# Eight-core Flamingo block: groups 0 and 1 in one strip, scores for four heads at once, two pairs of spare products out, the order of two engines changed

## The chip, the cores and the metric

The kernel runs on all eight cores of one Trainium2 chip. Each core computes one of the eight sequences of the batch by itself; nothing is exchanged. The metric is the device time in microseconds of the slowest core. TensorE (PE) multiplies matrices, VectorE (DVE), ScalarE (ACT) and GpSimd (POOL) do the rest, SyncE (SP) issues most DMAs.

## What is computed

Two layers on x (112 tokens of 256 features per core), each a gated attention part and a gated feed-forward part. The change lies in the first attention:

```python
x = x + tanh(g_xattn[0]) * L0_xattn(layernorm(x), ctx)
x = x + tanh(g_ffn[0])   * L0_ffn(layernorm(x))       # 16 experts, 4 chosen, and a shared one
x = x + tanh(g_xattn[1]) * L1_xattn(layernorm(x), ctx, lens)
x = x + tanh(g_ffn[1])   * L1_ffn(layernorm(x))       # ternary weights, 8-bit activations
# L0_xattn: 16 heads of 16 features, 375 context keys + 112 own keys
q, k, v = split(x @ w_qkv.T)
k, v = concat(ctx_k, k), concat(ctx_v, v)
attn = softmax(q * 16**-0.5 @ k.T)
out = (attn @ v) @ w_proj.T + b_proj
```

## The kernel before

The four engines and SP each run an order written out by hand and meet at counting semaphores; every engine works its own list strictly in that order.

The 16 heads are four groups (`g` 0 to 3) of four heads. A head has a strip of 32 partitions, 16 rows for each of two groups; a pair of groups shares one projection (`heads_of`, L530), one tile of keys and one load of context keys (`keys[:, pair, :]`). Before, groups 0 and 2 make pair 0 and groups 1 and 3 make pair 1.

For each group the steps are:

- `scores` (L547): queries times all 487 keys into banks 0 to 3, a bank for each head. A unit is half a group (two heads, two of the four strips); unit 2g + h waits until the maximum of unit 2g + h - 2 has freed its banks. The matmuls of an f32 operand are two records each.
- `row_max` (VectorE, L829): the negated maximum of each row, for the two heads of a unit, into `nm`.
- `nm_t` (L554): a transpose of the group's maxima, after both units; `shift` (VectorE, L835) adds them to the queries.
- `scores_t` (L562): turned scores, keys in partitions, with the shift inside, into banks 4 to 7, from `turned_keys`, which POOL makes once for each group (`turned`, L327).
- `exp_heads` (ScalarE, L404): the exponentials of two heads (two banks) for each instruction; `scores_t` of the next group waits for them.
- `values` (L571): probabilities times values in four chunks of keys, with a column of ones for the sums; `sums_out` copies the result (VectorE, L841, for group 0; ScalarE, L410, for groups 1 to 3); `denominators` (L578) spreads the sums over the partitions; `inverse_of` (L846) and `divided` (L360 on POOL, L879 on VectorE) divide; `project` (L582) adds the group to the output; the residual update `xs` (L889) ends the attention.

Beside it: `own_v` (L537) projects the own values; `keep_warm` (L589) issues spare products of ones that nobody reads; VectorE's scan (L871), three POOL instructions (L352 to L354), an accumulating copy on ScalarE (L440) and `bound` on POOL (L365) find the patch ends for the second layer. ScalarE waits for POOL's three ahead of L440, and `sums_out(3)` follows L440 in its order.

Of the kernel before, what the change touches and what calls it, by code (L numbers as in the profile page):

```python
# [28 lines left out]
KEYS = S + T  # L29
# [14 lines left out]
(WARM_FIRST, WARM_X0, WARM_S, WARM_X1, WARM_GATE, WARM_LAST, WARM_X2, WARM_WIN, WARM_X3, WARM_W1,  # L44
 WARM_H, WARM_W2) = (10, 3, 2, 2, 2, 1, 2, 2, 8, 2, 14, 1)
# [22 lines left out]
def build_program():  # L68
# [24 lines left out]
    with ExitStack() as stack:  # L93
# [8 lines left out]
        def bank(i):  # L102
            return PS[:, i, :]
# [186 lines left out]
        def _(pool):  # L290
# [34 lines left out]
            def turned(group):  # L325

                g.tensor_scalar(turned_keys[:, group, :], keys[:, group % 2, :], mask[group // 2], one_row[group // 2],  # L327
                                ALU.mult, ALU.add).then_inc(s["tk_pool"], 1)
# [4 lines left out]
            turned(0)  # L333
            pool.wait_ge(in_k[1], 16)
            pool.wait_ge(s["kq_act"], 1)
            turned(1)
# [50 lines left out]
        def _(act):  # L387
# [8 lines left out]
            def query_out(g, at):  # L396

                a.activation(queries[:, g, :], bank(at)[:, T:2 * T], ACT.Copy, scale=mask[g // 2])\
                    .then_inc(s["kq_act"], 1)

            def exp_heads(g, h):

                act.wait_ge(s["st_pe"], 5 if g == 2 else 2 * g + 2 - h - (g == 3))
                a.activation(probsT[0:CH, g, 2 * h:2 * h + 2, :], PS[0:CH, 4 + 2 * h:6 + 2 * h, 0:4 * T], ACT.Exp,  # L404
                             scale=DH ** -0.5).then_inc(s["exp_act"], 1)

            def sums_out(g):

                act.wait_ge(s["av_pe"], g + 1)
                a.activation(sums[:, g, :], bank(value_bank(g))[:, 0:T], ACT.Copy).then_inc(s["sums_act"], 1)  # L410
# [4 lines left out]
            a.activation(tg[:, :], cst[:, C_G:C_G + 4], ACT.Tanh).then_inc(s["tanh_g"], 1)  # L415
            act.wait_ge(s["kq_pe"], 2)
            a.activation(keys[:, 1, S:KEYS], bank(6)[:, 0:T], ACT.Copy).then_inc(s["kq_act"], 1)
            act.wait_ge(s["kq_pe"], 3)
            query_out(1, 4)
            query_out(3, 4)  # L420
            act.wait_ge(s["kq_dve"], 2)
            query_out(2, 5)
# [12 lines left out]
            exp_heads(3, 1)  # L435
            exp_heads(3, 0)
            sums_out(1)
            sums_out(2)
# [77 lines left out]
        def _(pe):  # L516
# [9 lines left out]
            def heads_of(pair, which, at):  # L526

                for k in range(2):
                    column = (which * 2 + k) * 128
                    last = mm(bank(at)[:, which * T:(which + 1) * T], wqk[:, pair, column:column + 128],  # L530
                              xT[:, k * T:(k + 1) * T], start=k == 0, stop=k == 1)
                return last
# [7 lines left out]
            def scores(unit):  # L540

                g, h = divmod(unit, 2)
                if unit >= 2:
                    pe.wait_ge(s["max_dve"], unit - 1)
                for j in (2 * h, 2 * h + 1):
                    strip = slice(STRIP * j, STRIP * (j + 1))
                    last = mm(bank(j)[0:T, 0:KEYS], queries[strip, g, :], keys[strip, g % 2, 0:KEYS],  # L547
                              start=True, stop=True)
                last.then_inc(s["s_pe"], 1)
# [36 lines left out]
            def keep_warm(count, to):  # L586

                for _ in range(count):
                    mm(bank(to), onesb[:, 0:128], onesb[:, :], start=True, stop=True)  # L589
# [11 lines left out]
            pe.wait_ge(in_qk[1], 16)  # L601
            heads_of(1, 0, 6).then_inc(s["kq_pe"], 1)
# [3 lines left out]
            scores(1)  # L606
            heads_of(1, 1, 4).then_inc(s["kq_pe"], 1)
            own_v()
            pe.wait_ge(s["kq_act"], 2)
            pe.wait_ge(in_k[1], 16)  # L610
            scores(2)
            pe.wait_ge(s["kq_act"], 4)
            nm_t(0)
            scores(3)

            pe.wait_ge(s["max_dve"], 3)
            keep_warm(WARM_S, 0)
# [5 lines left out]
            scores(5)  # L623
            scores_t(0, (0, 1))
# [3 lines left out]
            pe.wait_ge(s["max_dve"], 5)  # L628
            keep_warm(WARM_S, 0)
# [24 lines left out]
            pe.wait_ge(s["exp_act"], 5)  # L654
            scores_t(3, (2, 3))
            pe.wait_ge(s["exp_act"], 6)
            scores_t(3, (0, 1))
# [3 lines left out]
            pe.wait_ge(s["exp_act"], 8)  # L661
            values(3, (0, 1))
            pe.wait_ge(s["sums_act"], 2)
            denominators(2)
            values(3, (2, 3))
# [133 lines left out]
        def _(dve):  # L799
# [24 lines left out]
            def row_max(unit):  # L824

                g, h = divmod(unit, 2)
                row = DH if g < 2 else 0
                dve.wait_ge(s["s_pe"], unit + 1)
                v.tensor_reduce(nm[0:T, g, 2 * h:2 * h + 2, row], PS[0:T, 2 * h:2 * h + 2, 0:KEYS], AX.X, ALU.max,  # L829
                                negate=True).then_inc(s["max_dve"], 1)  # L830
# [28 lines left out]
            row_max(2)  # L859
            dve.wait_ge(s["kq_dve"], 2)  # L860
            shift(0)
            row_max(3)
            row_max(4)
            dve.wait_ge(s["kq_act"], 4)
            shift(1)
            row_max(5)
            row_max(6)
            shift(2)
            row_max(7)
            dve.wait_ge(in_lens, 16)  # L870
            v.tensor_tensor_scan(ends[0:T, 0, :], ones[0:T, 0:1].broadcast_to([T, S]), lens[0:T, :], 0.0, ALU.mult,  # L871
                                 ALU.add).then_inc(s["totals_dve"], 1)
            sums_out(0)
            shift(3)
# [293 lines left out]
```

## Time and profile before

| | us |
|---|---|
| runs (three) | 81.65, 81.68, 82.42 |
| median | 81.68 |
| profiled execution, device time | 81.83 |
| its spans, first to last instruction, eight cores | 78.9 to 79.9 |
| span of its slowest core, core 3 | 79.9 |

The profile shows one execution. Times in rows count from the first instruction of the core. A row of the instructions in order of time has the start, the time that the run of like instructions took, the engine, the line, the operation, what is written and read, how many instructions are merged (x2), and in brackets the idle time of the engine before them with what ended it. "issue" in the chain of waits is time that nothing in the profile explains, as a semaphore's way from one engine to another.

### The profile page before, as it was taken

The page shows a single profiled execution, that of the slowest core. Times are in us where ns is not written, and L with a number is a line of the kernel's source. Part 1 is how long each engine was busy: PE and PEld are TensorE (multiplying, and loading weights), DVE is VectorE, ACT ScalarE, POOL GpSimd, SP SyncE. Part 2 cuts the span into 40 slices and gives each one's busy share as a digit, 9 for nine tenths or more (in the row PEclk, how much of TensorE's full clock was granted, in tenths as well). Part 3 has the DMA queues.
Part 4 walks back from the last instruction along what each step waited for, and adds up shares of the span by engine and source line. Part 5 has one row for each costly group of instructions (what it writes and reads, how often), then busy time and mean ns, then how long its engine had stood idle before and what let it go on. Part 6 is the DMA issues. An engine that isn't in the chain of part 4 may idle for free.

```text
span 79.7 us, 1931 instructions; the slowest of 8 cores (78.9 to 79.9 us)
## 1 busy us (share of the span) xinstructions
PE 68.5 (86%) x613; PEld 49.2 (62%) x613; DVE 49.4 (62%) x125; ACT 36.8 (46%) x68; POOL 18.0 (23%) x42
## 2 busy tenths in 40 slices
PE   0995899979999889768899999999999989699650
PEld 0322753367788666426799998899999535253430
DVE  3134248967794048453878698817895677599750
ACT  0710114056827841792535536936794822524720
POOL 5136799002109921542000000000000003300000
PEclk9999999999999999999999999999999999999999
DMA  0879899976989699897199999989400000000002
GB/s 0 164 177 297 232 290 187 239 151 47 225 279 279 173 304 286 212 310 230 68 283 218 308 285 301 238 338 228 183 4 0 0 0 0 0 8 0 0 0 58
DMA packets 5387, 13.15 MB, mean 165 GB/s; under 512 B 785, under 2 KB 1634, under 8 KB 5378
## 3 DMA queue, kind: packets, MB, share of 16 engines
q1 hardware_dynamic: 5090, 12.71, 60.0%
q10 hardware_dynamic: 288, 0.33, 1.6%
q8 instruction: 5, 0.08, 0.4%
q14 instruction: 4, 0.03, 0.2%
HBM read 12.92 MB, written 0.11 MB: 163 GB/s over the span
## 4 chain that ended last, share of the span: by engine, by line
PE 57%; DVE 19%; issue 9%; POOL 5%; DMA 4%; ACT 2%; DVEq 1%; POOLq 0%; ACTq 0%
PE banks L714 20%; PE banks L725 10%; PE banks L547 5%; DVE nm L829 4%; DMA xs<-x 4%; PE banks L589 3%; PE banks L562 2%; PE banks L530 2%; PE banks L582 2%; POOL ends L352 2%; PE banks L578 2%; POOL ends L353 2%; PE banks L786 1%; PE banks L766 1%; PE banks L571 1%
## 5 line engine op out<-in xcount | busy, mean ns | idle before, releaser
L589 PE MATMUL banks<-onesb 128*128 128x512 bf16 x51 | 15.0, 423 | 2.0 <-POOL keys L307 1.9
L714 PE MATMUL banks<-xT,ffn_sb 128*128 128x112 f32 x128 | 15.7, 276 | 0.0
L714 PEld LDWEIGHTS banks<-xT,ffn_sb 128*128 128x128 f32 x128 | 15.3, 192 | 0.3
L829 DVE TENSOR_REDUCE nm<-banks 112x2 f32<-112x974 f32 x8 | 9.3, 1170 | 2.3 <-PE banks L547 2.2
L404 ACT ACTIVATE probsT<-banks 125x896 f32<-125x896 f32 x8 | 7.1, 917 | 7.3 <-PE banks L562 7.3
L589 PEld LDWEIGHTS banks<-onesb 128*128 128x128 bf16 x51 | 5.2, 106 | 7.9 <-issue 5.0
L725 PE MATMUL banks<-ffn_sb,hT 128*112 128x256 f32 x36 | 9.4, 383 | 0.2 <-issue 0.2
L943 DVE SCALAR_TENSOR_TENSOR xs<-banks,gsg,xs 112x256 f32<-112x256 f32 x16 | 7.7, 480 | 1.0 <-PE banks L725 0.2
L547 PE MATMUL banks<-keys,queries 32*112 32x487 f32 x32 | 7.3, 604 | 0.4 <-DVE queries L855 0.4
L380 POOL TENSOR_TENSOR rs<-rsum,cst_sb 112x1 f32<-112x1 f32 x1 | 0.6, 605 | 29.4 <-DVE u L1026 29.4
L562 PE MATMUL banks<-shifted,turned_keys 32*125 32x112 f32 x128 | 7.0, 277 | 0.0
L479 ACT ACTIVATE silu<-banks 128x224 f32<-128x224 f32 x8 | 2.9, 357 | 8.4 <-PE banks L714 8.4
L725 PEld LDWEIGHTS banks<-ffn_sb,hT 128*112 128x112 f32 x36 | 5.7, 177 | 1.5 <-issue 0.8
L562 PEld LDWEIGHTS banks<-shifted,turned_keys 32*125 32x125 f32 x128 | 6.2, 183 | 0.3 <-issue 0.2
L846 DVE RECIPROCAL inverse<-banks 128x112 f32<-128x112 f32 x4 | 3.4, 858 | 4.2 <-PE banks L578 4.1
L471 ACT ACTIVATE w_sb<-w_sb,magic,wsc 128x1024 f32<-128x1024 f32 x4 | 4.9, 1235 | 0.6 <-DVE wsc L930 0.6
L921 DVE TENSOR_TENSOR hT<-banks,silu 128x224 f32<-128x224 f32 x8 | 3.1, 385 | 3.4 <-ACT silu L479 3.1
L394 ACT ACT_TABLE_LOAD x3 | 3.8, 1283 | 2.1 <-POOL keys L307 2.0
L571 PE MATMUL banks<-probsT,vst 125*32 125x112 f32 (+1 forms) x128 | 4.1, 263 | 0.1
L571 PEld LDWEIGHTS banks<-probsT,vst 125*32 125x32 f32 (+1 forms) x128 | 2.9, 110 | 0.6 <-issue 0.2
L547 PEld LDWEIGHTS banks<-keys,queries 32*112 32x112 f32 x32 | 2.0, 170 | 1.9 <-issue 1.7
L457 ACT ACTIVATE w1q<-w_sb 128x1024 bf16<-128x1024 f32 x2 | 2.1, 1048 | 2.4 <-DMA w_sb<-w 2.4
(170 smaller groups left out, 101.7 us busy)
## 6 DMA issues: line engine op xcount, KB each, us to landing
ffn_sb<-ffn SPq DMA_DIRECT2D x9, 512.0 KB, 5.3
ffn_sb<-ffn SPq DMA_DIRECT2D x9, 256.0 KB, 5.5
w_sb<-w SPq DMA_DIRECT2D x4, 512.0 KB, 7.8
rows_sb<-rows SPq DMA_DIRECT2D x1, 784.0 KB, 8.4
vraw<-vctx SPq DMA_DIRECT2D x1, 384.0 KB, 8.5
keys<-kctx SPq DMA_DIRECT2D x2, 187.5 KB, 5.8
win_sb<-win SPq DMA_DIRECT2D x1, 257.0 KB, 5.3
wqk_sb<-wqk ACTq DMA_DIRECT2D x1, 256.0 KB, 5.6
```

The costliest lines, as they stand in the source:

```text
L394: a.activation(warm[:, :], ones[:, 0:1], function)
L404: a.activation(probsT[0:CH, g, 2 * h:2 * h + 2, :], PS[0:CH, 4 + 2 * h:6 + 2 * h, 0:4 * T], ACT.Exp, scale=DH ** -0.5).then_inc(s["exp_act ...
L471: a.activation(w_[:, cols], w_[:, cols], ACT.Identity, bias=magic[:, :], scale=wsc[:, 1, k:k + 1])\
L547: last = mm(bank(j)[0:T, 0:KEYS], queries[strip, g, :], keys[strip, g % 2, 0:KEYS], start=True, stop=True)
L562: last = mm(bank(4 + j)[0:CH, c * T:(c + 1) * T], turned_keys[strip, g, c * CH:(c + 1) * CH], shifted[strip, g, :], start=True, stop=True)
L571: last = mm(bank(value_bank(g))[STRIP * j:STRIP * (j + 1), 0:T], vst[0:n_keys, c, g * GH + j, :], probsT[0:n_keys, g, j, c * T:(c + 1) * T ...
L589: mm(bank(to), onesb[:, 0:128], onesb[:, :], start=True, stop=True)
L714: last = mm(bank(b % 3)[:, i * T:(i + 1) * T], ffn[:, b, at:at + HID], from_[:, k * T:(k + 1) * T], start=k == 0, stop=k == 1)
L725: mine = mm(down_bank(b, e)[0:T, 0:D], hT[:, b % 2, e * T:(e + 1) * T], ffn[:, b, 1024 + e * D:1024 + (e + 1) * D], start=not shared or e ...
L829: v.tensor_reduce(nm[0:T, g, 2 * h:2 * h + 2, row], PS[0:T, 2 * h:2 * h + 2, 0:KEYS], AX.X, ALU.max, negate=True).then_inc(s["max_dve"], 1)
L846: v.reciprocal(inverse[:, g * T:(g + 1) * T], bank(value_bank(g))[:, T:2 * T]).then_inc(s["rec_dve"], 1)
L943: v.scalar_tensor_tensor(out=xs[0:T, :], in0=down_bank(b, e)[0:T, 0:D], scalar=weight, in1=xs[0:T, :], op0=ALU.mult, op1=ALU.add, accum_ou ...
```

## The change

The groups of a pair are now 0 and 1, and 2 and 3: the host orders weights and context keys in that way, and strip rows, masks and rows of the maxima follow. `queries` of group 1 come from the first projection, and both halves of the second pair's projection run together after `scores(1)`. On TensorE `nm_t(0)` stands ahead of `scores(2)`, which runs together with `scores(3)`; both pairs of spare products (`WARM_S`) between the scores go; the last group's turned scores run for four heads at once. The last group's exponentials (`exp_last`) take half the chunks of all four heads each, where they took all the chunks of two heads. ScalarE copies `sums_out(1)` ahead of them. VectorE makes `shift(0)` ahead of the third maximum, and the scan last, behind `sums_out(0)` and `shift(3)`.

```diff
@@ -41,8 +41,8 @@
...
 QB, Q_EPS = 127.0, 1e-5
-(WARM_FIRST, WARM_X0, WARM_S, WARM_X1, WARM_GATE, WARM_LAST, WARM_X2, WARM_WIN, WARM_X3, WARM_W1,
- WARM_H, WARM_W2) = (10, 3, 2, 2, 2, 1, 2, 2, 8, 2, 14, 1)
+(WARM_FIRST, WARM_X0, WARM_X1, WARM_GATE, WARM_LAST, WARM_X2, WARM_WIN, WARM_X3, WARM_W1,
+ WARM_H, WARM_W2) = (10, 3, 2, 2, 1, 2, 2, 8, 2, 14, 1)
 H_PIECES = ((0, 512), (512, 768), (768, H4))
@@ -324,16 +324,16 @@
...
-                g.tensor_scalar(turned_keys[:, group, :], keys[:, group % 2, :], mask[group // 2], one_row[group // 2],
+                g.tensor_scalar(turned_keys[:, group, :], keys[:, group // 2, :], mask[group % 2], one_row[group % 2],
                                 ALU.mult, ALU.add).then_inc(s["tk_pool"], 1)
...
             turned(0)
+            turned(1)
             pool.wait_ge(in_k[1], 16)
-            pool.wait_ge(s["kq_act"], 1)
-            turned(1)
+            pool.wait_ge(s["kq_act"], 2)
             turned(2)
@@ -395,14 +395,21 @@
...
-                a.activation(queries[:, g, :], bank(at)[:, T:2 * T], ACT.Copy, scale=mask[g // 2])\
+                a.activation(queries[:, g, :], bank(at)[:, T:2 * T], ACT.Copy, scale=mask[g % 2])\
                     .then_inc(s["kq_act"], 1)
...
-                act.wait_ge(s["st_pe"], 5 if g == 2 else 2 * g + 2 - h - (g == 3))
+                act.wait_ge(s["st_pe"], 5 if g == 2 else 2 * g + 2 - h)
                 a.activation(probsT[0:CH, g, 2 * h:2 * h + 2, :], PS[0:CH, 4 + 2 * h:6 + 2 * h, 0:4 * T], ACT.Exp,
                              scale=DH ** -0.5).then_inc(s["exp_act"], 1)
+
+            def exp_last(half):
+
+                act.wait_ge(s["st_pe"], 6)
+                cols = slice(half * 2 * T, (half + 1) * 2 * T)
+                a.activation(probsT[0:CH, NG - 1, :, cols], PS[0:CH, 4:8, cols], ACT.Exp, scale=DH ** -0.5)\
+                    .then_inc(s["exp_act"], 1)
@@ -413,13 +420,12 @@
...
             a.activation(tg[:, :], cst[:, C_G:C_G + 4], ACT.Tanh).then_inc(s["tanh_g"], 1)
+            act.wait_ge(s["kq_dve"], 2)
+            query_out(1, 5)
             act.wait_ge(s["kq_pe"], 2)
-            a.activation(keys[:, 1, S:KEYS], bank(6)[:, 0:T], ACT.Copy).then_inc(s["kq_act"], 1)
-            act.wait_ge(s["kq_pe"], 3)
-            query_out(1, 4)
+            a.activation(keys[:, 1, S:KEYS], bank(4)[:, 0:T], ACT.Copy).then_inc(s["kq_act"], 1)
+            query_out(2, 4)
             query_out(3, 4)
-            act.wait_ge(s["kq_dve"], 2)
-            query_out(2, 5)
             act.wait_ge(s["v_pe"], 1)
@@ -432,9 +438,9 @@
...
             exp_heads(2, 0)
-            exp_heads(3, 1)
-            exp_heads(3, 0)
             sums_out(1)
+            exp_last(0)
+            exp_last(1)
             sums_out(2)
@@ -544,7 +550,7 @@
...
                     strip = slice(STRIP * j, STRIP * (j + 1))
-                    last = mm(bank(j)[0:T, 0:KEYS], queries[strip, g, :], keys[strip, g % 2, 0:KEYS],
+                    last = mm(bank(j)[0:T, 0:KEYS], queries[strip, g, :], keys[strip, g // 2, 0:KEYS],
                               start=True, stop=True)
@@ -598,35 +604,31 @@
...
             heads_of(0, 1, 5).then_inc(s["kq_pe"], 1)
-            pe.wait_ge(in_qk[1], 16)
-            heads_of(1, 0, 6).then_inc(s["kq_pe"], 1)
             pe.wait_ge(in_k[0], 16)
...
             scores(1)
+            pe.wait_ge(in_qk[1], 16)
+            heads_of(1, 0, 4)
             heads_of(1, 1, 4).then_inc(s["kq_pe"], 1)
             own_v()
-            pe.wait_ge(s["kq_act"], 2)
+            nm_t(0)
+            pe.wait_ge(s["kq_act"], 1)
+            scores(2)
+            scores(3)
             pe.wait_ge(in_k[1], 16)
-            scores(2)
-            pe.wait_ge(s["kq_act"], 4)
-            nm_t(0)
-            scores(3)
-
-            pe.wait_ge(s["max_dve"], 3)
-            keep_warm(WARM_S, 0)
+            pe.wait_ge(s["kq_act"], 3)
             scores(4)
...
             scores(5)
+            pe.wait_ge(s["kq_act"], 4)
             scores_t(0, (0, 1))
...
-            pe.wait_ge(s["max_dve"], 5)
-            keep_warm(WARM_S, 0)
             scores(6)
@@ -651,17 +653,16 @@
...
             pe.wait_ge(s["shift_dve"], 4)
-            pe.wait_ge(s["exp_act"], 5)
-            scores_t(3, (2, 3))
             pe.wait_ge(s["exp_act"], 6)
-            scores_t(3, (0, 1))
+            scores_t(3, (2, 3, 0, 1))
             values(2, (0, 1, 2, 3))
...
             denominators(1)
-            pe.wait_ge(s["exp_act"], 8)
+            pe.wait_ge(s["exp_act"], 7)
             values(3, (0, 1))
...
             denominators(2)
+            pe.wait_ge(s["exp_act"], 8)
             values(3, (2, 3))
@@ -824,7 +825,7 @@
...
                 g, h = divmod(unit, 2)
-                row = DH if g < 2 else 0
+                row = 0 if g % 2 else DH
                 dve.wait_ge(s["s_pe"], unit + 1)
@@ -856,22 +857,23 @@
...
             row_max(1)
-            row_max(2)
             dve.wait_ge(s["kq_dve"], 2)
             shift(0)
+            row_max(2)
             row_max(3)
             row_max(4)
-            dve.wait_ge(s["kq_act"], 4)
+            dve.wait_ge(s["kq_act"], 1)
             shift(1)
...
             row_max(6)
+            dve.wait_ge(s["kq_act"], 4)
             shift(2)
             row_max(7)
+            sums_out(0)
+            shift(3)
             dve.wait_ge(in_lens, 16)
...
                                  ALU.add).then_inc(s["totals_dve"], 1)
-            sums_out(0)
-            shift(3)
             def divided(g):
@@ -1108,7 +1110,7 @@
...
-        groups = w.reshape(128, 2, NG, GH, DH)[:, :, pair::2]
+        groups = w.reshape(128, 2, NG, GH, DH)[:, :, 2 * pair:2 * pair + 2]
         return groups.transpose(0, 1, 3, 2, 4).reshape(128, -1)
@@ -1159,7 +1161,7 @@
...
             **shared, "x": own(np.asarray(x)[c]),
-            "kctx": own(ctx[:, :D].T.reshape(2, 2, GH, DH, S).transpose(2, 0, 3, 1, 4).reshape(128, 2, S)),
+            "kctx": own(ctx[:, :D].T.reshape(2, 2, GH, DH, S).transpose(2, 1, 3, 0, 4).reshape(128, 2, S)),
...
             "patches": own(ctx[:T]), "lens": own(np.asarray(mask_BxS2_if0)[c:c + 1])})
```

## Rows read from the trace of the kernel before

**Rows 1.** Cores: span and mean granted clock of the slowest core.

```profile
core 3: 79.9 us, clock 0.994
```

**Rows 2.** Page, groups by line: form, count, busy us, mean ns, idle before, releaser.

```profile
L404 ACT ACTIVATE probsT<-banks 125x896 f32<-125x896 f32 x8 | 7.1, 917 | 7.3 <-PE banks L562 7.3
```

**Rows 3.** Chain of waits in order of time: start us, us, what.

```profile
15.10 0.59 PE banks L589 x2
...
18.42 0.43 PE banks L589 x2
...
26.90 1.00 POOL ends L354
...
28.05 0.28 ACT sums L410
```

**Rows 4.** VectorE in order of time, 11 to 25 us.

```profile
11.26 2.25 DVE L829 TENSOR_REDUCE nm<-banks 112x2 f32<-112x974 f32 x2 [1.33 <-PE banks L547]
13.78 1.17 DVE L829 TENSOR_REDUCE nm<-banks 112x2 f32<-112x974 f32 x1 [0.27 <-PE banks L547]
...
18.52 0.27 DVE L835 TENSOR_TENSOR shifted<-banks,queries 128x112 f32<-128x112 f32 x1 [0.54 <-PE banks L554]
...
23.00 0.93 DVE L871 TENSOR_TENSOR_SCAN ends<-ones,lens_sb 112x375 f32<-112x375 f32 x1
...
24.07 0.28 DVE L835 TENSOR_TENSOR shifted<-banks,queries 128x112 f32<-128x112 f32 x1
```

**Rows 5.** TensorE in order of time, 10 to 30 us.

```profile
10.07 1.09 PE L547 MATMUL banks<-keys,queries 32*112 32x487 f32 x8 [0.39 <-DVE queries L855]
...
12.60 1.07 PE L547 MATMUL banks<-keys,queries 32*112 32x487 f32 x4
13.65 0.29 PE L554 MATMUL banks<-cst_sb,nm 112*128 112x112 f32 x1
13.87 1.07 PE L547 MATMUL banks<-keys,queries 32*112 32x487 f32 x4
...
15.62 0.66 PE L547 MATMUL banks<-keys,queries 32*112 32x487 f32 x2
...
18.94 0.58 PE L562 MATMUL banks<-shifted,turned_keys 32*125 32x112 f32 x6
...
22.58 1.14 PE L562 MATMUL banks<-shifted,turned_keys 32*125 32x112 f32 x32
...
28.47 0.45 PE L578 MATMUL banks<-sums,cst_sb 128*128 128x112 f32 x2 [0.69 <-ACT sums L410]
28.84 0.59 PE L571 MATMUL banks<-probsT,vst 125*32 125x112 f32 x16
...
29.77 0.59 PE L571 MATMUL banks<-probsT,vst 125*32 125x112 f32 x16
```

**Rows 6.** ScalarE in order of time, 23 to 31 us.

```profile
23.84 1.73 ACT L404 ACTIVATE probsT<-banks 125x896 f32<-125x896 f32 x2 [1.55 <-PE banks L562]
26.44 1.73 ACT L404 ACTIVATE probsT<-banks 125x896 f32<-125x896 f32 x2 [0.87 <-PE banks L562]
...
28.34 0.54 ACT L440 ACTIVATE ends<-ends 112x375 f32<-112x375 f32 x1
28.74 0.23 ACT L440 ACTIVATION_READ_ACCUMULATOR ends<-ends 112x1 f32 x1
30.49 0.26 ACT L410 ACTIVATE sums<-banks 128x112 f32<-128x112 f32 x1 [1.52 <-PE banks L571]
```

**Rows 7.** Windows: start:end, length, busy (instructions) by engine, PEclk, DMA share, GB/s.

```profile
34.00:37.00 3.00, 2.01 (x12) 0.93 (x10) 1.73 (x6) 2.95 (x5) 1.60 (x4) 1.00 0.88 284
...
76.00:80.00 4.00, 0.94 (x9) 0.66 (x7) 0.92 (x3) 0.40 (x1) 0.00 (x0) 0.86 0.10 29
```

**Rows 8.** TensorE in order of time, spare products at the start and near the end.

```profile
1.87 4.42 PE L589 MATMUL banks<-onesb 128*128 128x512 bf16 x10 [1.87 <-POOL keys L307]
...
66.54 1.89 PE L589 MATMUL banks<-onesb 128*128 128x512 bf16 x8
```

## The prediction, made blind

> **What bounds the kernel now.** I read the spans of the cores first, then the groups by line and the chain of waits of the slowest core, and then the instructions in order of time on VectorE, TensorE and ScalarE from 9 to 34 us. Core 3 is the slowest, with 79.9 us [rows 1]; the profiled execution took 81.83, so 1.9 us lie around the span, and the median of the runs, 81.68, lies 0.15 below it. What the sum below adds I add to the median.
>
> The groups say that ScalarE's eight exponentials were busy for 7.1 us and stood 7.3 for turned scores [rows 2]: in the attention TensorE and VectorE hand work to each other, and ScalarE follows. In order of time that is a loop: a row maximum frees two banks, the next scores go into them, and turned scores stand behind these on TensorE. The first maxima run back to back (two in 2.25 us, so 1.08 apart) [rows 4]; later ones wait for scores.
>
> The chain of waits has one link that the code does not bear out. It goes from the POOL work on `ends` to the copy of the sums at 28.05 [rows 3]. That copy (`sums_out(1)`) does not wait for POOL: it stands in ScalarE's order right behind the last exponential. Two exponentials fill 1.73 us and one lasts 0.917 [rows 2, 6], so the second starts 0.82 after the first, at 27.26, and the copy follows 0.79 later. POOL was done at 27.90 by chance at the same moment; the wait for it belongs to the accumulating copy at 28.34, one instruction on. So `ends` is not on the path yet, and the scan that feeds it can be moved until its slack is gone.
>
> **Front: the second group's scores.** Before, `scores(2)` started at 12.60, as soon as the first maximum had freed its banks, and its maximum at 13.78, 1.18 later [rows 4, 5]. After, `nm_t(0)` stands ahead of it on TensorE. That waits for the second maximum, done at 11.26 + 2.25 = 13.51, and starts at 13.65 as before; scores follow it by 0.22 (13.65 to 13.87) [rows 5]. Four heads take no longer than two: eight records 1.09, four records 1.07 [rows 5]. So `scores(2)` and `scores(3)` run at 13.87, and the third maximum starts at 13.87 + 1.18 = 15.05 where it was at 13.78: 1.27 later. TensorE does save a pass of 1.07, but in front of an engine that waits for VectorE anyway. `shift(0)` falls into the new hole on VectorE (13.5 to 15.05), so nothing is late through it.
>
> **Front: the spare products.** Before, the third maximum ended at 13.78 + 1.17 = 14.95, the first pair of spare products came at 15.10 and `scores(4)` at 15.62 [rows 3 to 5]: the pair costs 0.52. After, `scores(4)` starts 0.15 behind the maximum: 15.05 + 1.17 + 0.15 = 16.37. That is 15.62 + 0.75. Everything behind it on TensorE, `scores_t(0, (2, 3))` first, moves by 0.75 too, and so the exponential, `nm_t(1)`, `shift(1)` and `scores_t(1)`.
> The second pair, at 18.42 in the chain [rows 3], gives nothing back. `scores_t(1)` stands behind it at 18.94, but that is 0.42 behind the start of `shift(1)` at 18.52 [rows 4, 5], so it is the shift that lets it go, and the shift is 0.75 late. Bounds of this term: 0 as I take it, −0.52 if the pair were what held the loop.
> From there each step waits for the one before it (shift, turned scores, exponential, `nm_t`, values) through to the third group's exponentials: they end at 23.84 + 1.73 = 25.57 before [rows 6] and at 26.32 after.
>
> **What the moves cost beside that.** Projecting the second pair of groups in one piece puts four more records, some 0.5 us, ahead of `own_v`. They end before 13.65, in the time in which `nm_t(0)` waits for VectorE; with that cover gone they would cost 0.5. `query_out(1, 5)` falls into ScalarE's idle time ahead of the next projection; the copies of the second keys and of queries 2 and 3 come some 0.4 us later and are wanted by `scores(4)` at 16.37. On POOL `turned(2)` and `turned(3)` wait for that copy and are wanted past 23 us. No DMA is moved and SP's order stays. `sums_out(0)` ahead of the scan lets the first denominators go earlier; nobody on the path waits for these.
>
> **Tail: the last group.** Count from the end of the third exponentials (E = 25.57 before). Before, the last group's turned scores ran in two halves, then both exponentials, then `sums_out(1)`, the denominators at 28.47, half the values at 28.84, denominators again and the last values at 29.77 [rows 5]: E + 4.20. After, all four heads' turned scores wait for both exponentials of group 2, so they start later, but `sums_out(1)` stands ahead, and `denominators(1)` and the first half of the values run under the second exponential. From E: 0.15 to TensorE, as behind the maximum; 1.26 from turned scores of four heads to their exponential (22.58 to 23.84) [rows 5, 6]; 0.82 to the second; 0.79 to `sums_out(2)`; 0.42 from such a copy to the denominators (28.05 to 28.47) [rows 3, 5]; 0.37 to the values (28.47 to 28.84). Sum 3.81, that is 0.39 less than 4.20. I take the new exponential (four banks of 224 columns, where it was two of 448) at the old 0.917 [rows 2], the row nearest to it, with the same 896 elements. Bounds for it: 0.54, ScalarE's copy of 375 columns [rows 6], and as much above, 1.29; for the two of them −0.75 to +0.75.
>
> **Sum.** +1.27 − 0.52 − 0.39 = +0.36, with nothing to hide it, since the last values lead through the last denominators and the projection to all that follows. 81.68 + 0.36 = 82.04; I say 82.1, or 82.2 for an execution like the profiled one.
>
> **Rivals.**
> *The clock falls.* The granted clock stood at full level in every stretch up to 76 us, even from 34 to 37, where TensorE was busy for 2.01 of 3.00 us; in the last stretch, with 0.94 of 4.00 busy, the mean is 0.86, so it fell to the 1.2 GHz level once TensorE was mostly idle [rows 7]. After, TensorE has nothing from about 15.0 to 16.37, and before that only a transpose and one pass of scores since 13.1: some 1.4 us of work in 3.3, thinner than from 34 to 37. For it: the spare products taken out stood in just this place. Against it: the hole is short and dense work follows. The price: spare products at the start come 0.44 apart (ten in 4.42) and later 0.24 (eight in 1.89) [rows 8], so work takes about twice as long at the lower level. `scores(4)`, with turned scores beside it, is a pass of 1.07 on the path, and `scores(5)` with the rest of the turned scores a second one [rows 5]: 1.1 more if the first alone falls into it, 2.1 if both do. I take 1.4, since the second pass waits for a maximum part of the time: 83.5. It decides as soon as it costs 0.5 us.
> The Trainium skill, "TensorE: Matmul & The Clock Gate", Part 1, says that the throttled state is the default and that activity releases it, which speaks for this rival; the trace agrees with its last stretch [rows 7]. By the row of 34 to 37 the time is 82.1, by the rule 83.5.
> *`ends` becomes the bound.* The scan now stands behind `shift(3)`: 24.07 + 0.75 + 0.28 = 25.1 where it started at 23.00 [rows 4], 2.1 later. POOL would be done at 30.0, and the accumulating copy and its read (0.63 from 28.34 to 28.97) hold ScalarE to 30.7 or 30.8. `sums_out(3)` behind them wants to start at 30.49 + 0.36 = 30.85 [rows 6]. Slack near 0.1: from there each us counts in full; 0.4 more gives 82.5.
> *The spare products set the pace.* Both pairs stand in the chain [rows 3]. If VectorE's loss of 1.27 found slack, the change gives 0.52 + 0.52 + 0.39 = 1.43: 80.3. Against it: each unit of scores waits in the code for the maximum two units back, so the loss is passed on.
> *The late start is made up on the way.* Then the tail alone counts: 81.68 − 0.39 = 81.3. Between exponentials ScalarE has idle time, but it is TensorE's waiting that makes it.
>
> **How the numbers follow.** Forecast, 82.1 within 81.8 to 82.5: 0.50. Clock: 0.27. `ends`: 0.06, half of it past +1% (82.5). Spare products: 0.09. Made up: 0.08. A measurement of this kernel can tell about 1%, 0.8 us. Faster by over 1%: 0.09. Within: 0.50 + 0.08 + 0.03 = 0.61. Slower: 0.27 + 0.03 = 0.30. The range takes in 81.3 and 83.5, also the exponential's bounds, and leaves out the spare products' case and part of the clock's tail.
>
> **What would show it.** Third row maximum at about 15.05, `scores(4)` at 16.4, third exponentials ending near 26.3, last values starting near 30.1 and the residual update `xs` 0.4 later than before. Right about the tail: one denominators' pass and half of the values ahead of the last `sums_out`. Wrong: a third maximum before 14.5; a granted clock under full level between 16 and 20 us; `sums_out(3)` that starts right behind the accumulating copy; an exponential of four banks that takes over 1 us.

## The result and the profile after

The changed kernel took 86.59 us (median of 4 runs, 85.39 to 86.97), the kernel before beside it 82.05 (4 runs, 81.65 to 82.67): a ratio of 1.046, 95% interval 1.029 to 1.063. The forecast was 82.1, its range 81.3 to 83.5, so the time lies 3.1 us above the range, on the side to which the text gave 0.30.

The cores no longer agree. Before, all eight had spans of 78.9 to 79.9 us and the slowest was [rows 1]. Four rows of the view of the cores after:

```profile
core 0: 84.4 us, clock 0.980
...
core 3: 80.8 us, clock 0.979
core 4: 81.3 us, clock 1.000
...
core 6: 83.1 us, clock 0.938
```

A yardstick that leaves out when a core starts and how it ends is the time from the first row maximum to the residual update `xs`, the end of the attention. Before it was 22.41 or 22.42 us on all eight cores. After it is 27.20, 27.20 and 26.63 on cores 0 to 2, 26.05 on core 6, 24.13 to 24.18 on cores 3, 5 and 7 and 23.99 on core 4. From `xs` to the end each core takes 46.0 to 46.3 in both kernels. So all of the loss is in the attention, and it is not one loss but several, in different sizes on different cores.

The front went as forecast. VectorE of core 0 after, in order of time (start us, us, what):

```profile
11.15 2.25 DVE L830 TENSOR_REDUCE nm<-banks 112x2 f32<-112x974 f32 x2 [1.33 <-PE banks L553]
...
14.96 2.25 DVE L830 TENSOR_REDUCE nm<-banks 112x2 f32<-112x974 f32 x2 [0.74 <-PE banks L553]
```

The third maximum comes 3.81 behind the first, where it was 2.52 [rows 4]. TensorE of core 0 after, in the same columns; in brackets the idle time ahead and what ended it:

```profile
13.54 0.29 PE L560 MATMUL banks<-cst_sb,nm 112*128 112x112 f32 x1 [0.56 <-DVE nm L830]
13.78 1.20 PE L553 MATMUL banks<-keys,queries 32*112 32x487 f32 x8
16.28 0.66 PE L553 MATMUL banks<-keys,queries 32*112 32x487 f32 x2 [1.30 <-DVE nm L830]
...
24.72 0.31 PE L560 MATMUL banks<-cst_sb,nm 112*128 112x112 f32 x1
27.36 0.98 PE L577 MATMUL banks<-probsT,vst 125*32 125x112 f32 x32 [2.33 <-issue]
28.27 0.47 PE L584 MATMUL banks<-sums,cst_sb 128*128 128x112 f32 x2
28.67 2.04 PE L568 MATMUL banks<-shifted,turned_keys 32*125 32x112 f32 x32
30.64 1.63 PE L577 MATMUL banks<-probsT,vst 125*32 125x112 f32 x32
...
34.50 0.57 PE L577 MATMUL banks<-probsT,vst 125*32 125x112 f32 x10 [0.58 <-issue]
```

The row at 27.36 is the new thing. It is `values(1)`, which in the code waits for nothing that is late: its exponentials have long ended, and the row names "issue", not another engine. TensorE stands 2.33 us there, and 0.58 once more at 34.50. Between the two stops lie 124 products, each with its weight load, and 8 waits: 256 instructions. The page of the slowest core after, queues and groups:

```profile
q8 instruction: 5, 0.08, 0.4%
...
L577 PE MATMUL banks<-probsT,vst 125*32 125x112 f32 (+1 forms) x128 | 5.1, 293 | 3.0 <-issue 2.9
```

An engine's own program comes by DMA. Queue 8 brought five packets, 0.08 MB, so 16 KB each, and 256 instructions fill one if each has 64 bytes. No row names its engine; that it is TensorE is read from the times: on all four cores that stop, TensorE goes on 1.3 to 1.5 us after one of these packets has ended. The Trainium skill, "Runtime: NRT & Kernel Launch", section "Instruction fetch mechanics", says that an engine's instruction memory is refilled in blocks of 16 KiB, 256 instructions, which the sequencer fetches over a DMA queue of its own while it executes. The two stops agree, 256 instructions apart. It adds that the cost of crossing a block is "mostly hidden"; here 2.33 us of it are not, and the measurement decides.

When does the block arrive? In the kernel before its packet starts between 16.8 and 18.3 us on every core; after, at 24.98, 23.96, 23.48, 18.25, 23.90, 20.30, 21.58 and 18.32 on cores 0 to 7. The queues of the kernel before, core 3, 18.0 to 19.3 us (packets, MB, share), where the block starts at 18.13:

```profile
q8 instruction: 1, 0.02, 5.0%
```

and of the kernel after, core 0, 24.9 to 26.2 us, with the issue of the `rows` load on SP before it:

```profile
16.74 0.33 SPq L256 DMA_DIRECT2D rows_sb<-rows  x1
...
q8 instruction: 1, 0.02, 5.2%
```

The `rows` load (784 KB) was issued at 16.74 and landed at 25.16. The block came with its end, 24.98 to 26.07, and TensorE went on 1.3 later. On cores 1, 2 and 4 it started at 23.96, 23.48 and 23.90, where the load landed at 24.09, 25.39 and 23.64. On the cores where the block was earlier (3, 5, 6 and 7, at 18.25 to 21.58) TensorE does not stop.

Those cores lost time otherwise. One window of core 3 and one of core 6 after (start:end, length, busy by engine, PEclk, DMA share, GB/s):

```profile
16.00:19.40 3.40, 3.40 (x40) 3.21 (x37) 1.85 (x2) 0.92 (x1) 0.00 (x0) 0.50 0.97 185
...
16.00:25.80 9.80, 9.80 (x106) 8.46 (x110) 5.40 (x7) 4.28 (x6) 0.75 (x2) 0.50 0.81 217
```

The granted clock is at its 1.2 GHz level from about 16 us on, to 19.4 to 19.8 on cores 3, 5 and 7 and to 25.8 on core 6, though TensorE was busy there throughout. It fell within 0.4 us of the end of the hole of 1.30 us ahead of `scores(4)`. On cores 0, 1 and 2 it falls later, at 27.6 to 33.9, behind the stops: hence turned scores of 2.04 (28.67) and values of 1.63 (30.64) on core 0.

### The profile page after: what moved, and what is told of

It reads as the page before. It is cut to its first block, busy times and chain, and to the rows that moved or that the text cites. A ratio compares the mean times of both kernels' runs of the same rounds, so it can differ in the third digit from the quotient of the medians.

```text
span 84.4 us, 1919 instructions; the slowest of 8 cores (80.8 to 84.4 us)
## 1 busy us (share of the span) xinstructions
PE 67.9 (80%) x606; PEld 50.2 (59%) x609; DVE 49.6 (59%) x125; ACT 36.9 (44%) x68; POOL 18.0 (21%) x42
## 4 chain that ended last, share of the span: by engine, by line
PE 58%; DVE 15%; issue 12%; DMA 8%; ACT 3%; DVEq 1%; ACTq 1%
PE banks L715 18%; PE banks L726 9%; DMA wqk_sb<-wqk 8%; PE banks L568 6%; PE banks L577 6%; PE banks L553 5%; DVE nm L830 3%; PE banks L584 2%; PE banks L588 2%; PE banks L536 1%; PE banks L787 1%; PE banks L560 1%; PE banks L767 1%; PE banks L794 1%; ACT h L509 1%
## 5 line engine op out<-in xcount | busy, mean ns | idle before, releaser
L595 PE MATMUL banks<-onesb 128*128 128x512 bf16 x44 | 12.4, 416 | 1.9 <-POOL keys L307 1.9
L404 ACT ACTIVATE probsT<-banks 125x896 f32<-125x896 f32 x6 | 5.4, 916 | 7.1 <-PE banks L568 7.0
L553 PE MATMUL banks<-keys,queries 32*112 32x487 f32 x32 | 6.5, 602 | 2.1 <-DVE nm L830 1.3
L577 PE MATMUL banks<-probsT,vst 125*32 125x112 f32 (+1 forms) x128 | 5.1, 293 | 3.0 <-issue 2.9
L577 PEld LDWEIGHTS banks<-probsT,vst 125*32 125x32 f32 (+1 forms) x128 | 3.7, 124 | 3.9 <-issue 3.7
L327 POOL TENSOR_SCALAR turned_keys<-keys,cst_sb 128x500 f32<-128x500 f32 x4 | 3.0, 755 | 1.8 <-ACT keys L426 1.4
```

The costliest lines, as they stand in the source:

```text
L577: last = mm(bank(value_bank(g))[STRIP * j:STRIP * (j + 1), 0:T], vst[0:n_keys, c, g * GH + j, :], probsT[0:n_keys, g, j, c * T:(c + 1) * T ...
```

## The experiments

Kernels whose name begins with a_ are the changed kernel with an edit, those with b_ the kernel before with one. The kernel before measured 81.58 to 81.89 beside them.

**Is the `rows` load what the block waits for?** a_rows_late issues it later; SP works its list in order, so the loads behind it can come later too (the next one on core 0 at 18.77, where it was 18.31). b_rows_early is the kernel before with that load 0.8 to 1.7 us sooner on six of the cores.

```diff
+            sp.wait_ge(s["st_pe"], 2)
             sp.dma_start(rows[0:T, :], rows_in.broadcast_to([T, R_N])).then_inc(in_rows, 16)
```

> The changed kernel with one edit: SP waits for the second turned scores (st_pe 2, about 18.6 us) before it issues the 784 KB load of `rows`. Theory F (TensorE's program is fetched in 16 KB blocks; the block that holds values(1) is asked for at about 17.4, behind the load of `rows` issued at 16.3 to 17.7, and TensorE starves until it has landed): the block lands by about 19 on every core, the idle time of 1.0 to 2.3 us ahead of values(1) is gone on all cores. First maximum to residual update then 22.41 + 0.36 = 22.8 us on a core whose clock stays up and about 24.1 on one whose clock falls at 16 (as on cores 3 and 7 of the changed kernel); median 82 to 83.5. Theory C (the clock alone; the idle time ahead of values(1) has another cause): no change, 85.4 to 87.

```diff
+            sp.dma_start(rows[0:T, :], rows_in.broadcast_to([T, R_N])).then_inc(in_rows, 16)
             sp.dma_start(gate[:, :, :], gate_in).then_inc(in_gate, 16)
             sp.dma_start(win[:, :], win_in).then_inc(in_win, 16)
-            sp.dma_start(rows[0:T, :], rows_in.broadcast_to([T, R_N])).then_inc(in_rows, 16)
```

> The kernel before with one edit on SP alone: the load of `rows` is issued at about 15.4, ahead of gate and win, instead of at 16.5; no engine's work changes. Theory F: the request for the block (about 16.4, once the fourth maximum has let scores(5) go) now stands behind that load, so TensorE idles ahead of values(1) as in the changed kernel, by 0.5 to 2 us; 82.5 to 84. Theory C or any cause on the engines: no change, within 0.3 of 81.7 to 82.0.

a_rows_late took 82.87 us, ratio 1.016 (1.011 to 1.021): 3.7 us of the loss are gone. SP, TensorE and ScalarE of its core 0:

```profile
18.36 0.33 SPq L257 DMA_DIRECT2D rows_sb<-rows  x1
...
24.50 0.98 PE L578 MATMUL banks<-probsT,vst 125*32 125x112 f32 x32
26.32 1.14 PE L569 MATMUL banks<-shifted,turned_keys 32*125 32x112 f32 x32 [0.44 <-ACT probsT L405]
27.39 0.98 PE L578 MATMUL banks<-probsT,vst 125*32 125x112 f32 x32
...
27.58 1.73 ACT L412 ACTIVATE probsT<-banks 125x896 f32<-125x896 f32 x2 [1.25 <-PE banks L569]
...
30.28 0.19 ACT L447 ACTIVATION_READ_ACCUMULATOR ends<-ends 112x1 f32 x1
30.70 0.26 ACT L418 ACTIVATE sums<-banks 128x112 f32<-128x112 f32 x1 [0.24 <-PE banks L578]
```

`values(1)` at 24.50 has no idle time ahead, on no core; the block starts at 18.8 to 20.0. From first maximum to `xs` seven cores take 23.20 us, and core 1, whose clock fell at 15.54, takes 23.92. b_rows_early took 82.46, ratio 1.005 (1.001 to 1.009). On core 7 SP issued the load at 15.32, the block came at 21.36, and TensorE stopped, in the kernel before, with no engine's work touched:

```profile
15.32 0.33 SPq L253 DMA_DIRECT2D rows_sb<-rows  x1
...
23.92 0.47 PE L562 MATMUL banks<-shifted,turned_keys 32*125 32x112 f32 x3 [0.43 <-issue]
```

It stopped there in front of turned scores, not of `values(1)`. In order of TensorE's records it is the same place: behind 443 of them (442 on core 0 of this kernel and of a_spare, where one is missing) in this kernel, in the changed one, in a_order, a_pad and a_spare alike, whichever product stands there. So the stop belongs to a place of the program, not to a piece of work.

**Which part of the change makes the block late?** Three candidates: the spare products that are gone, the later third maximum, the place in the program (four products, four weight loads and two waits are gone and one wait is new: nine instructions fewer ahead of `values(1)`, four fewer ahead of the wait for the first exponential, which stands ahead of `nm_t(1)`).

a_spare puts both spare pairs back:

```diff
+            pe.wait_ge(s["max_dve"], 3)
+            keep_warm(WARM_S, 0)
             scores(4)
...
+            pe.wait_ge(s["max_dve"], 5)
+            keep_warm(WARM_S, 0)
             scores(6)
```

> The changed kernel with both pairs of spare products back, ahead of scores(4) and scores(6), nothing else. Theory C: the clock stays at full level from 8 to 35 us on all cores and the time comes to 81.68 + 1.27 - 0.39 = 82.6. Theory F: the clock stays up at 16 us, but the request for the block comes no earlier (it stands behind the wait for the fourth maximum), so the idle time ahead of nm_t(3) or values(1) stays, 1 to 3 us on most cores, and the time is 84 to 86.

85.27 us (83.14 to 87.28, 5 runs, too far apart for an interval). Blocks at 18.3 to 23.3, stops of 0.16, 0.43 and 0.70 on cores 0, 5 and 4, and the clock still fell near 16 us, on cores 6 and 7. Stops and falls are fewer than in the changed kernel (four stops of 0.95 to 2.33, four falls), but the spare products alone cure neither.

a_order takes back the new order of `scores(2)` and `nm_t(0)` (and of the third maximum and `shift(0)`), nothing else:

```diff
-            nm_t(0)
             pe.wait_ge(s["kq_act"], 1)
             scores(2)
+            nm_t(0)
             scores(3)
...
-            shift(0)
             row_max(2)
+            shift(0)
             row_max(3)
```

> The changed kernel with scores(2) ahead of nm_t(0) on TensorE and the third maximum ahead of shift(0) on VectorE again, as before the change; spare products stay out, the tail stays new. Theory F: the fourth maximum ends 1.1 us earlier, near 16.2, the block is asked for ahead of the load of `rows` and lands by 19; no idle time ahead of values(1). Theory C: little idle time on TensorE at 15 us, so the clock stays up. Both: first maximum to residual update 22.41 - 0.52 - 0.39 = 21.5 us, 80.8. If VectorE's late third maximum is not what delays the request, the idle time ahead of values(1) stays and the time is over 83.

85.47 us, ratio 1.045 (1.039 to 1.051): a miss by 4.7. On core 1 the third maximum is only 2.96 behind the first and the hole ahead of `scores(4)` is 0.19, but the block came at 24.09, and so VectorE and TensorE:

```profile
11.38 2.25 DVE L830 TENSOR_REDUCE nm<-banks 112x2 f32<-112x974 f32 x2 [1.33 <-PE banks L553]
14.34 1.17 DVE L830 TENSOR_REDUCE nm<-banks 112x2 f32<-112x974 f32 x1 [0.71 <-PE banks L553]
...
26.47 0.78 PE L577 MATMUL banks<-probsT,vst 125*32 125x112 f32 x24 [2.05 <-issue]
```

All eight cores stop, for 0.68 to 2.32 us. No clock fell near 16 us. So the clock's fall there goes with the late third maximum, and the late block does not. That left the place in the program. a_order_pad and a_pad add five tiny products (ten instructions) where TensorE waits for constants anyway, a_order_pad2 adds two of them:

```diff
             keep_warm(WARM_FIRST, 7)
+            for _ in range(5):
+                mm(bank(7)[:, 0:1], onesb[:, 0:128], onesb[:, 0:1], start=True, stop=True)
```

> The changed kernel with the old order of scores(2) and nm_t(0) and of the third maximum and shift(0), which by itself still measured 85.5 us with the block landing at 22 to 24, and the same five tiny products at the front. Theory (the place in the program decides): the block lands at 17 to 19, no idle ahead of values(1), first maximum to residual update 22.4 to 22.9 us, time 81.0 to 81.8 (before: 81.6, less 0.4 for the tail, plus what is left of the front). Rival (something else in the change delays the block: the one strip, the order of the key copies): it lands at 22 to 24 again and the time stays at 85 to 86.

> The changed kernel with five tiny products (128 x 1 into bank 7, so ten TensorE instructions, as many as the change took out ahead of the turned scores' first wait) put among the first warm-up products, where TensorE waits for constants anyway. Everything behind keeps its order. Theory (the next 16 KB block of TensorE's own program is asked for at a fixed place of the program; ten instructions fewer put that place behind the wait for the first exponential, and so the request behind the 784 KB rows load): the place is back ahead of that wait, the block lands near 18 us instead of 21 to 25, no idle time ahead of values(1), first maximum to residual update 23.2 us on most cores, as where the rows load came later; 82.9 us, up to 84 if the clock still falls on some cores at 16 us. Rival (it is the later third maximum that makes the request late, whatever the place in the program): the block still lands at 21 to 25, stalls of 1 to 2.3 us stay, 85 to 87 us.

> The changed kernel with the old order of scores(2), nm_t(0), the third maximum and shift(0), and with two tiny products (four TensorE instructions) at its front, where five (ten instructions) gave 81.5 us and none 85.5. Theory (the place of the request in the program moves with each instruction ahead of it, and has to be passed before the wait for the first exponential): four are enough if the place lies within four instructions behind that wait, block at 17 to 19 and 81.5 us; if it lies further behind, the block lands at 20 to 24 and 84 to 86 us. Rival (the number of instructions is not what matters, but that TensorE is kept a little longer at the front): no difference between two and five products, 81.5 us, and the block as early as with five.

a_order_pad took 81.52 us, ratio 0.998 (0.996 to 1.001): ten instructions that compute nothing took 4 us off a_order. Blocks start at 17.7 to 19.0, and first maximum to `xs` is 22.17 to 22.19 on seven cores. TensorE of its core 1 at `values(1)`, with no idle time:

```profile
23.80 0.98 PE L577 MATMUL banks<-probsT,vst 125*32 125x112 f32 x32
```

a_pad (85.24, 83.55 to 85.91, 4 runs) is half a cure: blocks at 18.8 to 22.8, stops of 0.43 and 0.97 on two cores only, the clock down near 16 us on three others, and 23.01 to 23.07 on the three that met neither. Its slowest core, core 6 with a span of 83.0, has no stop: its clock was down from 15.49 to 25.73, and it took 26.05 to `xs`. a_order_pad2 is unclear: no stop in the profiled execution (blocks 17.8 to 19.5, 81.22 us), but 82.51 to 87.84 in three more runs.

Then the other way round: the kernel before with ten instructions fewer should stop too, if the place alone decides; b_one_wait adds the single wait by which it then still differs from a_order, and a_order_merged takes that wait out of a_order; b_late makes its stream as late as a_order's with two unused maxima on VectorE.

```diff
 b_no_spare:
-            pe.wait_ge(s["max_dve"], 3)
-            keep_warm(WARM_S, 0)
             scores(4)
...
-            pe.wait_ge(s["max_dve"], 5)
-            keep_warm(WARM_S, 0)
             scores(6)
 b_one_wait, on top:
+            pe.wait_ge(s["kq_act"], 4)
             scores_t(0, (0, 1))
 a_order_merged, on top of a_order:
-            pe.wait_ge(s["kq_act"], 3)
+            pe.wait_ge(s["kq_act"], 4)
             scores(4)
...
-            pe.wait_ge(s["kq_act"], 4)
             scores_t(0, (0, 1))
 b_late, on top of b_no_spare:
             row_max(1)
+            v.tensor_reduce(idle[0:T, 0:1], keys[0:T, 0, 0:KEYS], AX.X, ALU.max)
+            v.tensor_reduce(idle[0:T, 1:2], keys[0:T, 0, 0:128], AX.X, ALU.max)
             row_max(2)
```

> The kernel before without the two spare pairs (ten TensorE instructions fewer: four products, their four weight loads, two waits), nothing else of the change. Theory (place in the program): the block that holds values(1) lands at 21 to 25 instead of 17 to 18, idle time of 0.7 to 2.3 us ahead of values(1) on most cores, 84 to 86 us. Rival (the spare products only cost their time): the stream gains at most the 0.5 us of the first pair or nothing, 81.0 to 81.7 us. Second rival (they held the clock): clock falls near 16 us on most cores at a cost of 1.4 us, no idle ahead of values(1), 83 us.

> The kernel before without the two spare pairs (81.44 us, block on time) and with one more TensorE instruction, a wait for the fourth key or query copy ahead of scores_t(0, (0, 1)), where the changed kernel has it; that wait has long been met. Theory (the place of a single instruction): exp(0,1) to nm_t(1) becomes 0.43 us, the block lands at 22 to 24, idle of 0.7 to 2.3 us ahead of values(1), 84 to 86 us. Rival: nothing happens, 81.4 us.

> The changed kernel with the old order of scores(2), nm_t(0), the third maximum and shift(0) (85.5 us by itself, 81.5 with ten TensorE instructions more at its front), and here with one instruction fewer: the wait for the fourth key or query copy is taken together with the wait for the third, ahead of scores(4), where both copies have long been made, instead of standing alone ahead of scores_t(0, (0, 1)). Theory (the place of a single instruction decides on which side of the wait for the first exponential the next block of the program is asked for; the kernel before without its spare products has just one instruction fewer ahead of that wait than the 85.5 us one, and its block is on time): block at 17 to 19 us, 0.25 us from the end of exp(0,1) to nm_t(1) instead of 0.43, no idle ahead of values(1), 81.2 to 81.8 us. Rival (it is something else in the stream of the changed kernel, a little later by 0.4 us, that makes the request late): block at 22 to 24, 0.43 us, 85 to 86 us.

> The kernel before without the two spare pairs (81.3 to 81.4 us, block on time), with two maxima over key columns that nobody uses put on VectorE ahead of the third maximum, so that it and everything behind it comes some 0.4 to 0.5 us later, as late as in the changed kernel with its old order; layout, strips and copies are those of before. Theory (with ten instructions fewer it is a matter of how late the stream is: by 0.45 us more the request for the block falls behind the rows load): block at 20 to 24 us on most cores, idle ahead of values(1), 84 to 86 us. Rival (the one strip itself, with its other order of products and copies, delays the block): block at 17 to 19, no idle, 81.4 + 0.45 = 81.9 us.

None of the three theories held. b_no_spare 81.44 us, ratio 0.997 (0.994 to 0.999), b_one_wait 81.26, 0.996 (0.994 to 0.999), a_order_merged 85.62, 1.047 (1.042 to 1.053), b_late 83.06, 1.012 (1.007 to 1.016) with no stop in the profiled execution: 22.56 on seven cores, 23.68 on core 3, whose clock fell at 16.32, though the hole ahead of its `scores(4)` was 0.55 and not 1.30. The profiled execution of all fifteen kernels, by TensorE's records ahead of the wait for the first exponential:

| kernel | front | records ahead | block starts, us | cores that stop |
|---|---|---|---|---|
| before, b_tail | old | 217 | 16.8 to 18.3, 16.8 to 20.4 | 0 |
| b_no_spare, b_best | old | 212 | 17.3 to 19.2, 17.1 to 19.2 | 0 |
| b_one_wait | old | 213 | 16.9 to 18.5 | 0 |
| b_late | old, 0.4 later | 212 | 17.1 to 19.4 | 0 |
| b_rows_early | old | 217 | 17.9 to 21.4 | 2 |
| a_order | one strip | 213 | 22.0 to 24.1 | 8 |
| a_order_merged | one strip | 212 | 20.0 to 23.7 | 5 |
| a_order_pad2, a_order_pad | one strip | 217, 223 | 17.8 to 19.5, 17.7 to 19.0 | 0 |
| after | one strip, late maximum | 213 | 18.3 to 25.0 | 4 |
| a_spare, a_pad | one strip, late maximum | 218, 223 | 18.3 to 23.3, 18.8 to 22.8 | 3, 2 |
| a_rows_late | one strip, late maximum | 213 | 18.8 to 20.0 | 0 |

In these traces the old front has no stop with any count, unless the `rows` load is moved ahead. The front that shares a strip is hit with 212 or 213 records ahead and not with 217 or 223; with the late maximum 218 and 223 are hit too, on fewer cores. One execution of each kernel is little: two more of a_order_pad2 took 87.17 and 87.84 us, with single cores at 82.9 to 85.9, and one of the kernel before took 87.32, with one core at 85.4. No trace shows whether those cores stopped, so neither 217 records nor the old front is shown to be safe. In these traces it takes the new front and the shorter program together, or the late maximum. By what the new front moves the request for the block (its products and copies come in another order, and the stream is 0.4 us later) is not settled: being later alone did not do it, nor did one instruction, and no trace shows the time of the request.

**What are the parts worth by themselves?** b_no_spare is shown above. b_tail is the kernel before with the new tail alone, b_best has the new tail and no spare pairs.

```diff
-            exp_heads(3, 1)
-            exp_heads(3, 0)
             sums_out(1)
+            exp_last(0)
+            exp_last(1)
             sums_out(2)
...
-            pe.wait_ge(s["exp_act"], 5)
-            scores_t(3, (2, 3))
             pe.wait_ge(s["exp_act"], 6)
-            scores_t(3, (0, 1))
+            scores_t(3, (2, 3, 0, 1))
...
-            pe.wait_ge(s["exp_act"], 8)
+            pe.wait_ge(s["exp_act"], 7)
             values(3, (0, 1))
...
+            pe.wait_ge(s["exp_act"], 8)
             values(3, (2, 3))
```

> The kernel before with the new tail alone: the last group's turned scores for four heads in one call, its exponentials over four banks by halves of the columns, the second sums copied ahead of them. Theory: this part gives back the 0.39 us that it was costed at, 81.2 us, the block lands at 17 to 18 as before and no idle ahead of values(1) (that part of the program does not move). Rival (the order of ends on ScalarE takes it back, or the wait for the second sums delays the exponentials): 81.6 us, no difference.

> The kernel before without the two spare pairs and with the new tail, the two parts that measured 0.29 and 0.39 us less from the first maximum to the residual update; the front keeps its old order. Theory (the parts add, the program's place is that of the kernel without spare pairs): first maximum to residual update 21.73 us, 81.0 us. Rival (without the spare pairs the new tail is hidden behind something else, or the program's block falls late): 81.4 us or 84 to 86 us.

b_tail took 81.34, ratio 0.995 (0.993 to 0.998), and 22.02 to 22.05 us to `xs` on seven cores (22.11 on the eighth): 0.36 to 0.39 less, where the term was 0.39. b_best took 80.96, ratio 0.993 (0.990 to 0.996), 21.72 to 21.74 on all cores: the parts add (0.39 + 0.29), and it is 0.7% faster than the kernel before. TensorE and VectorE of b_no_spare, core 0 (first maximum at 11.12), show the 0.29:

```profile
14.97 0.66 PE L547 MATMUL banks<-keys,queries 32*112 32x487 f32 x2 [0.15 <-DVE nm L825]
...
18.09 0.28 DVE L831 TENSOR_TENSOR shifted<-banks,queries 128x112 f32<-128x112 f32 x1 [0.78 <-PE banks L554]
```

`scores(4)` starts 3.85 behind the first maximum, in the kernel before 4.37 on this core (4.36 in [rows 4, 5]): 0.52 gained. `shift(1)` starts 6.97 behind it, before 7.27: 0.30 are left, as the exponential of group 0 ends 2.48 behind the start of `scores(4)`, where it was 2.25.

## Why the prediction was wrong

**The second group's scores, +1.27: right.** The third maximum was 1.29 later than before, and `scores(4)` started 5.13 behind the first maximum, where 16.37 is 5.11 behind it.

**The spare products, −0.52: mis-sized.** 0.52 at `scores(4)`, as said, but 0.23 are given back in the turned scores behind it, so −0.29. So not everything behind `scores(4)` moved with it, as the text had it. That the second pair gives nothing was right: 0.30 are gained at `shift(1)`, ahead of it, and 0.29 at `xs`.

**The tail, −0.39: right.** It measured 0.36 to 0.39 alone. The new exponentials lasted as long as the old (two in 1.73 in both), and the second sums' copy left the path.

With these the sum is 22.41 + 1.29 − 0.29 − 0.39 = 23.02; the undisturbed cores of a_pad took 23.01 to 23.07. Added to the median, 82.3 us, inside the range.

**The step that failed: "No DMA is moved and SP's order stays."** It looked at the DMAs that the kernel issues. TensorE's program is one more, which the prediction put at nothing, and its block got behind the `rows` load. On core 0, from the 23.20 of a_rows_late: the stop of 2.33, less 0.44 of waiting for an exponential that it swallows (the row at 26.32 of a_rows_late), and 0.58 for the next block, make 25.67. The clock, which falls behind the stop, adds 0.90 on the turned scores (2.04 for 1.14) and 0.65 on the values (1.63 for 0.98): 27.2, as measured. Two things left out of this sum cancel: from start to start the next block costs 0.95, not 0.58, and 0.38 of waiting ahead of the second denominators is swallowed too. On core 4, without a fall, 23.20 + 1.23 − 0.44 = 23.99, as measured. The 0.17 between 23.02 and 23.20 is something else. From the end of the first exponential to `nm_t(1)`, on cores with a full clock, it is 0.42 or 0.43 in the changed kernel, in a_order and in a_rows_late, where the block is in time, and 0.25 or 0.26 before, in a_pad and in a_order_merged, where the block is late. What makes it stays open.

**The rival of the clock: it came true as well, and its price was wrong both ways.** The clock fell where the text put it, on four cores of eight. Where it was back by 19.8 it cost 0.72 (a_rows_late, core 1) to 1.12 (b_late, core 3) and not 1.4. On core 6, where it was back at 25.80 only, `xs` came 2.85 later than on the undisturbed cores of a_rows_late (26.05 for 23.20), and that core had no stop. Its span of 83.1 and the 2.0 that this execution had around its slowest span make 85.1, an estimate: even without a stop the profiled execution would have been above the range. The spare products do not keep it up: with them, in a_spare, it fell on two cores; without them and with an early third maximum, in b_no_spare, on none. By the full-level rows of 34 to 37 us [rows 7] the forecast took this hole for harmless; the chance of 0.27 was too low.

**`ends`: right.** In a_rows_late the read of the accumulating copy ended at 30.47 and `sums_out(3)` started at 30.70, still waiting for TensorE. **The spare products as pace: wrong side,** the loss of 1.27 is passed on in full (1.29). **A late start made up:** not seen.

## What to carry to other kernels

An engine's program is a DMA like the others, and here a bulk load issued just ahead of it stopped the engine at a place where the code waits for nothing. Idle time that ended in "issue", always at the same count of instructions and 256 apart, was its mark; issue a load that is wanted late behind the block, and look at the block's start in the trace whenever instructions ahead of it are added or taken out. Measure parts alone: here two of three were worth 0.7 us together, and the third cost more than they gave. And price a rival for the slowest of eight cores: the clock's fall cost some cores 1 us and one core 2.85.

## What was not expected of the hardware

A 16 KB block arrived within the range of 16.8 to 18.3 us in one kernel and at up to 25.0 in another, behind one load of 784 KB; the engine resumed 1.3 us after the block's packet had ended on core 0. Ten tiny instructions at the start of a program changed a kernel's time by 4 us. And one hole of 1.30 us brought the granted clock to its lower level on one to four of eight cores that ran the same program (four after, three in a_pad, two in a_spare, one in a_rows_late). On core 6, after and in a_pad, it stayed there for 10.2 us, though TensorE was busy for all of 9.80 us of it after.
